# Splitting the expert weights in pieces of 512 elements on GpSimd

## The diff under test

POOL's split of one expert is done in pieces of 512 elements per partition. For each piece it issues the same three instructions on a 512-element slice, with the same wait for the scaled piece before lo is written. An expert is eight pieces (24 instructions) in layers 0 and 2 and six pieces (18 instructions) in layer 1, where it was three instructions. The semaphore line of the split gets a step for each instruction, and TensorE waits for the last piece's lo. The elements computed, their order in memory, the loads and all other engines' programs are as before.

```diff
-            SPLIT = line(f"{X}_split_pool", "hi", "scaled", "lo")
+            PIECE = 512
+            PIECES = range((3 if n == 1 else 2) * K * F // PIECE)
+            SPLIT = line(f"{X}_split_pool", *(f"{w}{j}" for j in PIECES for w in ("hi", "scaled", "lo")))
+            SPLIT_END = f"lo{PIECES[-1]}"
...
                 def split(ep, half):
                     pool.wait_ge(in_w[half], (ep + 1) * 16 * len(names) + w_base)
-                    w32, hi, lo = wbuf[:, half, 0:WN], w16[half][:, 0, :], w16[half][:, 1, :]
-                    ws = ws_col[:, :].to_broadcast([P, WN])
-                    nc.gpsimd.tensor_tensor(hi, w32, ws, ALU.mult).then_inc(SPLIT.sem, 1)
-                    nc.gpsimd.tensor_tensor(w32, w32, ws, ALU.mult).then_inc(SPLIT.sem, 1)
-                    pool.wait_ge(*SPLIT.after("scaled", ep * 2 + half))
-                    nc.gpsimd.tensor_tensor(lo, w32, hi, ALU.subtract).then_inc(SPLIT.sem, 1)
+                    for j in PIECES:
+                        at = slice(j * PIECE, (j + 1) * PIECE)
+                        w32, hi, lo = wbuf[:, half, at], w16[half][:, 0, at], w16[half][:, 1, at]
+                        ws = ws_col[:, :].to_broadcast([P, PIECE])
+                        nc.gpsimd.tensor_tensor(hi, w32, ws, ALU.mult).then_inc(SPLIT.sem, 1)
+                        nc.gpsimd.tensor_tensor(w32, w32, ws, ALU.mult).then_inc(SPLIT.sem, 1)
+                        pool.wait_ge(*SPLIT.after(f"scaled{j}", ep * 2 + half))
+                        nc.gpsimd.tensor_tensor(lo, w32, hi, ALU.subtract).then_inc(SPLIT.sem, 1)
...
-                            pe.wait_ge(*SPLIT.after("lo", e + 1))
+                            pe.wait_ge(*SPLIT.after(SPLIT_END, e + 1))
...
-                pe.wait_ge(*SPLIT.after("lo", 0))
+                pe.wait_ge(*SPLIT.after(SPLIT_END, 0))
```

## What the kernel has to compute

```python
# layer 0: two matrices per expert (256x1024, 1024x256), gelu, top-2 gates
# layer 1: three matrices per expert (256x512, 256x512, 512x256)
gate = silu(einsum('th,ehf->etf', x, w1)); up = einsum('th,ehf->etf', x, w3)
expert_out = einsum('etf,efh->eth', gate * up, w2)
out = einsum('te,eth->th', combine, expert_out)
# layer 2: two matrices per expert (256x1024, 1024x256), relu, top-p gates
```

## Baseline

| what | value |
|---|---|
| median of 3 runs | 6467.26 us (6466.71 to 6469.55) |
| span of the profiled execution | 6458.9 us |
| median less that span | 8.4 us |
| busy: PE, DVE, ACT, POOL | 79%, 52%, 36%, 13% |

### Its profile

The page is one execution under the profiler, slowest core; times in us unless marked ns, Lnnn a source line. Parts: engine busy times, 40 slices in busy tenths (PEclk is TensorE's granted clock), DMA queues, the critical chain, the costliest instruction groups (busy, mean ns, idle before and its releaser), DMA issues.

```text
span 6458.9 us, 202333 instructions
## 1 busy us (share of the span) xinstructions
PE 5126.0 (79%) x78350; PEld 3256.7 (50%) x78350; DVE 3339.5 (52%) x10049; ACT 2309.9 (36%) x6267; POOL 814.1 (13%) x1627
## 2 busy tenths in 40 slices
PE   7777777777777777777788889878898979888985
PEld 4666666666666666666433334433343233333443
DVE  3444444444444444444555553267767864555434
ACT  4333333333333333333334334321117944343432
POOL 1000000000000000000212220032210021222000
PEclk8555555555555555555789989989999979899997
DMA  1000000000000000000010000010000010000000
GB/s 56 0 0 0 0 0 0 0 0 0 0 0 0 0 0 0 0 0 0 39 46 39 19 26 0 0 63 33 32 7 1 0 79 20 39 39 7 2 1 13
DMA packets 17536, 90.71 MB, mean 14 GB/s; under 512 B 2344, under 2 KB 4648, under 8 KB 8872
## 3 DMA queue, kind: packets, MB, share of 16 engines
q1 hardware_dynamic: 17472, 89.88, 3.6%
HBM read 87.58 MB, written 2.29 MB: 14 GB/s over the span
## 4 chain that ended last, share of the span: by engine, by line
PE 59%; DVE 21%; ACT 10%; issue 9%; DMA 0%; DVEq 0%; SPq 0%; ACTq 0%
PE bank L924 14%; PE bank L935 12%; PE bank L447 9%; PE bank L485 6%; PE bank L462 4%; DVE arg L552 3%; ACT e L531 3%; PE bank L1406 3%; DVE xT L1032 3%; ACT ex L533 2%; DVE al L565 2%; DVE negmax L557 2%; ACT tc L541 2%; ACT t_ig L538 2%; DVE hp L590 1%
## 5 line engine op out<-in xcount | busy, mean ns | idle before, releaser
L1009 DVE TENSOR_TENSOR big<-sq,big 128x512 f16<-128x512 f32 x640 | 532.9, 834 | 729.8 <-ACT sq L994 725.4
L447 PE MATMUL bank<-al,wbuf 128*128 128x4 f16 x24576 | 737.6, 166 | 164.4 <-DVE al L565 164.4
L447 PE MATMUL bank<-hp,wbuf 128*128 128x4 f16 x24576 | 808.2, 166 | 0.0
L447 PEld LDWEIGHTS bank<-al,wbuf 128*128 128x128 f16 x24576 | 695.2, 104 | 206.9 <-DVE al L565 206.9
L447 PEld LDWEIGHTS bank<-hp,wbuf 128*128 128x128 f16 x24576 | 734.1, 104 | 86.0 <-issue 86.0
L994 ACT ACTIVATE big<-bank,vec 128x512 f16<-128x512 f32 x512 | 352.0, 687 | 906.3 <-PE bank L924 662.7
L924 PE MATMUL bank<-nT,hist_h 128*128 (+1 forms) x2304 | 573.3, 391 | 65.9 <-DVE big L1004 38.9
L531 ACT ACTIVATE e<-arg 128x256 f32<-128x256 f32 x1024 | 383.3, 417 | 635.8 <-DVE arg L552 635.8
L462 PE MATMUL bank<-hp,wbuf 128*128 128x4 f16 x6144 | 278.3, 169 | 412.0 <-DVE hp L590 409.4
L924 PE MATMUL bank<-nT,hist_s 128*128 (+1 forms) x2304 | 563.2, 386 | 35.2 <-DVE big L1004 35.2
L935 PE MATMUL bank<-big,hist_h 128*128 128x512 f16 x1920 | 483.7, 389 | 90.4 <-DVE big L1009 90.4
(11 more groups left out here) (357 smaller groups left out, 6608.4 us busy)
## 6 DMA issues: line engine op xcount, KB each, us to landing
wbuf<-in_f_w SPq DMA_DIRECT2D x32, 1024.0 KB, 8.3
big<-gates_of_layer SPq DMA_DIRECT2D x24, 1024.0 KB, 4.8
wbuf<-in_f_w SPq DMA_DIRECT2D x24, 512.0 KB, 6.6
xT<-in_xT SPq DMA_DIRECT2D x1, 2048.0 KB, 8.5
out_x<-big SPq DMA_DIRECT2D x16, 128.0 KB, 1.7
big<-in_x_w SPq DMA_DIRECT2D x1, 1536.0 KB, 6.5
hist_h<-in_w_at SPq DMA_DIRECT2D x1, 1024.0 KB, 10.7
nT<-in_w_x SPq DMA_DIRECT2D x1, 1024.0 KB, 12.7
```

The source lines that it names most:

```text
L447: i = nc.tensor.matmul(GATE_OUT[g], w[:, part, k, g * P:(g + 1) * P], moving[:, k, lo * B:(lo + 1) * B], start=False, stop=False, skip_gro ...
L1009: nc.vector.tensor_tensor(lo, h, hi, ALU.subtract).then_inc(XL["hid"].sem, 1)
```

## Expected

DVE instructions with two SBUF inputs stall behind POOL's long split instructions, and TensorE idles. Winning 297 us in experts plus 20 in route phases, 317, takes the 6458.9 us span to 6142; plus 8.4, 6150 us; range 6105 to 6245.

## On the chip

The edit saved 5.1% of the run time.

The changed kernel takes 6139.72 us (median of 4 runs, 6134.32 to 6141.31) against 6468.4 for the kernel before, measured beside it: a ratio of 0.949 (95% interval 0.9479 to 0.9502). The forecast was 6150 us. By the medians the kernel fell by 328.7 us; the profiled span fell from 6458.9 to 6139.5 us, by 319.4. (Edits moved the lines: 774, 775 and 777 are now 779, 780 and 782; 824, 1009 and 1032 are 829, 1014 and 1037. The old line 1004 is now 1009.)

The account below looks back on a forecast made before the run.

Parts of the forecast that it names:

- The port: During POOL's splits, a DVE instruction with two SBUF inputs blocks until the POOL instruction ends; 19.4 us per split (13.7 layer 1).
- the rival of one DVE instruction per piece: During splits, DVE gets in only where POOL waits on its own semaphore, ahead of each lo; 6395 us, chance 0.07.
- the starving DVE: During splits, short POOL instructions keep the port and DVE stands until the split is over; 6648 us, chance 0.04.
- The traffic rival: POOL's reading as such slows DVE, so instruction size is nothing to it; loss grows with POOL's time; 6522 us, chance 0.03.
- Price of a piece: POOL's three 512-element instructions take 1.05, 1.05 and 1.15 us; a split ends after 33 us (27 in layer 1), costing nothing.
- Left per split: In the experts, TensorE still loses 1.0 us per split at the chunk ends, 18 in all; bounds 0 and 5.
- the lateness of low(2) at the first chunk end: At a split's first chunk end, DVE's second low is late by 3.4 us against TensorE's slack of 2.8; 0.6 lost.
- Route phases: Of 62 us of line 824 stalls, 12 stay and 30 come back in the gates' chains; 20 us won, bounds 0 and 40.
- The sum: Over the whole kernel, 297 us won in experts plus 20 in route phases, 317 us; forecast 6150 us.

Follow-up runs that it names:

- the sizes 1024 and 2048: Changed kernel with pieces of 1024 elements instead of 512: 6217.63 us; with pieces of 2048 (1536 in layer 1): 6345.85 us.
- the changed kernel's second trace: Changed kernel run again without any edit, as base for three further kernels: median 6137.61 us, ratio 0.9496 to the kernel before.
- the split moved away: Changed kernel, but POOL begins each route phase's second split only after DVE has written the gates: 6109.44 us, ratio 0.9451.

## Afterwards

### Why the prediction was right

**The port, right.** The unit that DVE waits for is one POOL instruction, and the handover at every end happens without POOL waiting on anything: line 780 follows 779 with no wait between, and takes 1.49 us in place of 1.04 where a DVE instruction slipped in. That settles the rival of one DVE instruction per piece, and the starving DVE with it. What the Trainium skill says on its page GPSIMD Engine Reference, section Instruction dispatch, that a core starts the next instruction as soon as its own share is done, did not keep the port from DVE at the boundaries shown. The traffic rival, 6522 us in the prediction, fell with the result and with the sizes 1024 and 2048.

**Price of a piece, right.** 1.04, 1.04 and 1.15 us against 1.05, 1.05 and 1.15. A split inside the experts takes 32 us (POOL busy 31.72 in the window) against 33 at most, and no TensorE wait for the last piece shows: the split ends near 3451, and TensorE needs it 62 us after its start, near 3480. The share of DVE in these 32 us was counted otherwise than it came: 13 instructions of 0.55 us each were allowed for, and 16 of the 24 POOL instructions are longer, a hi or a scaled piece by 0.45 (1.49 less 1.04) and a lo by 0.33 (1.48 less 1.15). The prediction's own rows give 0.45 too, 7.46 less 7.01.

**Left per split, mis-sized.** The term was 1.0 us per split, 18 in all. It measured 0.2 in layers 0 and 2 (83.35 less 83.1) and nothing in layer 1, 3 in all. The step that was too large is the lateness of low(2) at the first chunk end, 3.4 us. In the rows after, low(2) starts at 3422.92 and the two lows there end at 3425.89, so the first ends near 3424.4; without a split it would end 2.60 us after low(1) starts, at 3421.87. It is late by some 2.5, inside the slack of 2.8. Low(1) waited 0.04 us instead of 0.2, and the adds and low(2) some 0.84 each (3.09 for two adds instead of 1.41) instead of 1.05 to 1.15: a DVE instruction of 0.69 us holds POOL's next one for 0.45 only, so a turn of the two is some 1.5 us, and DVE, which works for 0.65 of it, waits for 0.84. The 0.2 us that are lost stand at the second chunk end, where 0.4 were taken: TensorE's `down(2)` there starts at 3445.66, 1.51 us after the `up` ahead of it in place of 1.30:

```profile
3442.86 1.46 PE L940 MATMUL bank<-big,hist_h 128*128 128x512 f16 x6
3444.15 1.46 PE L929 MATMUL bank<-nT,hist_h 128*128 x6
3445.66 1.47 PE L940 MATMUL bank<-big,hist_h 128*128 128x512 f16 x6
```

The experts phases won (102.46 - 83.35) x 6 + (75.86 - 62.14) x 6 + (102.53 - 83.37) x 6 = 312 us against 297.

**Route phases, right in sum by errors that cancel.** Forecast: 62 us of stalls, of which 12 stay on line 829 and 30 come back in the gates' chains. Measured: 6.6 stay on line 829 (21.3 less 12 x 1.22), and the chains are longer by 8.3, 9.4 and 5.9, together 23.6. A step was missing: with DVE early, TensorE's mean of the second pair of chunks ends last, and DVE idles some 4 us more in each layer (3.42 + 0.75 less 0.26 in layer 0), 12 us. 62 - 6.6 - 23.6 - 12 = 20. The spans of the phases give 418.2 - 395.8 = 22.4, and 27 with the changed kernel's second trace. So the sum came out by luck: two terms were too dear by 12 us together, and a wait of 12 us was not in it. (The chain of layer 0 has 20 instructions before the change, not 22; the eleven with two SBUF inputs are counted rightly.)

**The sum.** 312 + 22 = 334 us, where 297 + 20 = 317 were forecast. By the medians the kernel fell by 328.7, so the forecast of 6150 us was 10 too high, chiefly by the loss per split. The two profiled spans differ by 319 only, close to the forecast, but they are not a fair pair. In the runs of the changed kernel the time lies 1.8 us above the span (6141.31 and 6139.5), so the execution profiled before took some 6461 us, 6 less than the shortest of its four timed runs. The 8.4 us that were said to lie around the span, and that the forecast adds at its end, are thus for the most part the difference between two executions.

The 15 us between 334 and 319 are outside these phases: 6.9 lie ahead of the first split (3186.98 before, 3193.90 after), in the recurrent part whose instructions are the same, and 8 between and behind the experts phases. Much of this is scatter: the second trace of the changed kernel has its first split at 3190.97 and a span of 6125.2 us, 334 below the kernel before. Whether the longer POOL program has a part in it was not tried. The first split begins between 3186.98 and 3189.50 in the three kernels that split whole experts in the route phases, and between 3190.77 and 3194.74 in the seven with pieces there.

### What to carry to other kernels

When one engine's instruction shuts another out of a port, its length is a price that its own busy share doesn't show: look for instructions of the second engine that are ten times their usual length and end with the first one's. Cutting the long instruction into pieces costs its engine a fixed part each time and pays until the sum of the waits at the tightest place, here four DVE instructions in a row, fits into the slack of the engine that waits for them; a smaller piece wins next to nothing there (83.12 us in place of 83.35). Where there is no slack, as in a serial chain, move the shared work away from the chain instead.

### What was not expected

DVE's tensor_scalar, with one SBUF input, also waits for POOL: lines 883 and 884 take 0.92 and 1.07 us in the changed kernel, inside a split, and 0.23 and 0.22 (lines 885 and 886) with the split moved away. The eleven instructions counted for the gates' chain of layer 0 were thus thirteen. The Trainium skill names this on its page SBUF — State Buffer, section Who interferes with whom: tensor_scalar can run in a mode that uses both of VectorE's ports, and contends then. The rows agree, and show no such wait on the tensor_reduce of line 843, inside a split too (0.29 us, and 0.29 on line 845 with the split moved away).
